# A perceiver layer with a mixture of experts on one core: three pieces of the shared network behind the first expert tile, one behind the last

## The chip, the core and the metric

The kernel runs on one core of one Trainium2 chip. The metric is the device time of one execution in microseconds. A core has TensorE (PE in the profile, its weight loads PEld), VectorE (DVE), ScalarE (ACT), GpSimd (POOL), SyncE (SP, which here only issues transfers) and 16 DMA engines. Each engine works through its own list in order; semaphores join the lists.

## The reference, cut to what matters

```python
x = x + xattn(layernorm(x), ctx, ctx)      # causal attention, 16 heads, x is (2, 512, 512)
x = x + attn(layernorm(x))                 # a gated linear recurrence
x = x + ffn(layernorm(x))                  # below; 1024 tokens, H=512, I=1024, E=32
# ffn:
shared_out = (silu(x @ shared_gate_w) * (x @ shared_up_w)) @ shared_down_w
logits = x @ gate_w; expert = argmax(logits); xs = x * sigmoid(max(logits))
sorted_x = xs[argsort(expert)]
d = (silu(sorted_x @ gate[e]) * (sorted_x @ up[e])) @ down[e]   # each token by its own expert e
return shared_out + d[inverse of the sort]
```

All is float32. One expert has three matrices of 2 MB; 32 experts are 201 MB, against 6 MB for the shared network.

## The kernel before, in words

Three stages follow each other: attention, recurrence, and the expert stage, which fills the second half of the span and is the one that the change touches.

**Expert tiles.** The experts are ordered by how many tokens they drew, and TILES lists 34 tiles of 64 or 32 token rows in a fixed order of 32 places; places 0 to 31 are experts, two of them with two tiles. For tile n TensorE does four steps: gate(n) and up(n) (both recorded at L1466), hidden_transposed(n) (L1472) and down(n) (L1481). Between them ScalarE takes silu (L618), VectorE multiplies (L1093) and copies the transposed product (L1100), ScalarE copies the result out (L634) and issues its stores to ys_sorted (L637). In TensorE's list the order is gate(n+1), hidden_transposed(n), up(n+1), down(n), then the fillers of tile n, and after tile 0 also rows_transposed(1) (L1457), which needs the second group of token rows xe. GpSimd loads xe (L436) from xs_sorted, after its eight scatters into xs_sorted (L427) have landed.

**Weights.** The list of SP loads each expert's gate, up and down matrix (in_rg, in_ru, in_rd, all at L356) into one of two places in SBUF (ring). The load for place p waits until the tiles of place p-2 have used the matrix that it overwrites: LAST[p-2] is the last tile of that place. The down matrix of place 1 (and everything behind it on SP) waits for the eight scatters too.

**The shared network** is cut into 32 pieces, called units: four quarters of 256 tokens by eight chunks of 128 hidden columns. Unit m on TensorE is shared_part(m) (16 matmuls, L1395) and shared_down(m) (4 matmuls, L1381); between them ScalarE takes silu (L611) and VectorE multiplies (L1011). EARLY units go ahead of tile 0, PER_TILE[n] units follow tile n (fillers), and TRAIL units follow the last tile (TRAILING):

```python
FILLED = [EARLY + sum(PER_TILE[:n]) for n in range(len(TILES) + 1)]
TRAILING = range(FILLED[-1], len(UNITS_SH))
```

As a filler, unit m does shared_down(m-1) and then shared_part(m); so shared_down(m-1) of a second filler must wait for ScalarE and VectorE. A trailing unit does shared_part(m) first and shared_down(m-1) after it. ScalarE, VectorE and TensorE walk over fillers(n) and TRAILING in the same order.

**The end.** When all stores of tile results have landed, GpSimd gathers the rows of the eight token tiles back (L452, in the order 0, 3, 1, 4, 2, 5, 6, 7) into fin, then adds the residual, which holds the shared result, to tiles 0, 1, 2, 6 and 7 (L460). VectorE, behind its last unit, adds it to tiles 3, 4 and 5 (L1128), and then adds the last quarter's sums from PSUM to tiles 6 and 7 (L1132), each after GpSimd's add to that tile. SP stores tile by tile in the order 0, 3, 1, 4, 2, 5, 6, 7 (L396).

Of the kernel before, what the change touches and what calls it, by code (L numbers as in the profile page):

```python
# [49 lines left out]
def perceiver_layer(nc, x, ctxT, Wq, Wk, Wv, Wo, WinT, WoutT, WpT, gate_w, sg, su, sd, rg, ru, rd,  # L50
# [10 lines left out]
    with ExitStack() as ctx:  # L61
# [212 lines left out]
        CHUNKS = I // P  # L274
        UNITS_SH = [(quarter, c) for quarter in range(NT // 2) for c in range(CHUNKS)]

        EARLY, TRAIL = 1, 3
        PER_TILE = [1, 0, 2, 2, 1, 0, 0, 0, 2, 2, 1, 0, 0, 0, 1, 0, 1, 0, 1, 1, 0, 1, 0, 1, 1, 1, 2, 1, 2, 1, 2, 1, 0, 0]
        FILLED = [EARLY + sum(PER_TILE[:n]) for n in range(len(TILES) + 1)]
        assert FILLED[-1] + TRAIL == len(UNITS_SH)  # L280

# [1338 lines left out]
```

How the kernel before makes its waits and increments, by code:

```python
        @block.sync  # L299
# [10 lines left out]
            sp.dma_start(wk_s, rows_of(Wk, D)).then_inc(ld_wk, 16)  # L310
            sp.dma_start(cT, rows_of(ctxT, TOK)).then_inc(ld_ctx, 16)
            sp.dma_start(wq_s, rows_of(Wq, D)).then_inc(ld_wq, 16)
            sp.dma_start(wv_s, rows_of(Wv, D)).then_inc(ld_wv, 16)
            sp.dma_start(wo_s, rows_of(Wo, D)).then_inc(ld_wo, 16)
            sp.dma_start(gw[:, :, :], rows_of(gate_w, E)).then_inc(ld_gw, 16)
            for u in range(len(UNITS)):
                for i, name in enumerate("kq"):
                    sp.wait_ge(kq_lo, 2 * u + i + 1)
                    if u >= 2:
                        sp.wait_ge(at_s, PER_UNIT * (u - 1))
                    for part, sfx in enumerate(("hi", "lo")):
                        sp.dma_start(kq_parts[u % 2, i, part, :, :, :].rearrange("h d n -> (h d) n"),
                                     parts[f"{name}_{sfx}"].bitcast(f32)).then_inc(kq_st, 16)
                    sp.wait_ge(kq_st, 32 * (2 * u + i + 1))
                    dst = (kst, qst)[i][u % 2]
                    for g in range(4):
                        part = g % 2 if i == 0 else g // 2
# [2 lines left out]
                if u == 1:  # L333
                    sp.wait_ge(zeroed, 1)
                    for t in range(SLOTS // P):
# [3 lines left out]
                        sp.dma_start(ys_sorted[t * P:(t + 1) * P, :], zero[:, :]).then_inc(ys_filled, 16)  # L340
            sp.wait_ge(kq_mm, 2 * len(UNITS))
            sp.dma_start(wp_s, rows_of(WpT, 3 * NCH)).then_inc(ld_rec, 16)
```

## Time and profile before

| | us |
|---|---|
| median of 3 runs | 1020.41 (1018.38 to 1020.77) |
| the profiled execution | 1019.16 |
| its span, first to last instruction | 1017.5 |
| TensorE busy | 904.0 (89%) |
| VectorE busy | 379.9 (37%) |
| ScalarE busy | 279.5 (27%) |
| GpSimd busy | 39.6 (4%) |
| queue of SP (weights and stores) | 259.55 MB |

Busy shares are means over stages with different limits. In the 40 slices of the page TensorE is nearly full in the expert stage, and so are the 16 DMA engines from about 540 us on (9 tenths or more, about 425 GB/s), so neither row alone says which of them sets the end.

### The profile page before, as it was taken

Reading aid. Unit: us, or ns where it says so; the run is one execution under the profiler, and the core shown is the slowest. Engines: PE = TensorE matmul, PEld = TensorE weight load, DVE = VectorE, ACT = ScalarE, POOL = GpSimd, SP = SyncE. Lnnn points to the kernel's source line nnn. Section 1 sums busy time; section 2 is a strip of 40 time slices with the busy share of each in tenths; the row PEclk is TensorE's granted clock in tenths of the full one; section 3 lists DMA queues with packets and bytes.
Section 4 is the critical chain, followed back from the end, with each engine's and each line's share of the span. In section 5 each row is a group of like instructions: output and inputs, shape, how many; then the busy total and the mean of one; then the engine's idle time right before and its main releaser. Section 6 shows DMA issues by size and latency. Waiting matters only on the chain.

```text
span 1017.5 us, 15222 instructions
## 1 busy us (share of the span) xinstructions
PE 904.0 (89%) x6184; PEld 511.7 (50%) x6184; DVE 379.9 (37%) x815; ACT 279.5 (27%) x581; POOL 39.6 (4%) x50
## 2 busy tenths in 40 slices
PE   5986869989879999978868999999999999998995
PEld 4733435555554444434635655654444544665673
DVE  1715647778883455667701011111010010011114
ACT  2513424455552765571400010010101000000000
POOL 0000000000000000000030000000000000000005
PEclk9997979999999999989988999999999999999998
DMA  9161944444645000046189999999999999999975
GB/s 371 73 168 41 364 123 125 125 125 125 187 164 230 1 1 1 0 165 248 59 342 423 429 425 376 426 429 373 429 427 427 426 428 426 428 427 426 424 314 167
DMA packets 45016, 271.32 MB, mean 267 GB/s; under 512 B 6160, under 2 KB 10768, under 8 KB 30992
## 3 DMA queue, kind: packets, MB, share of 16 engines
q1 hardware_dynamic: 36752, 259.55, 64.7%
q0 software_dynamic: 2240, 7.34, 2.0%
q10 hardware_dynamic: 5952, 3.41, 1.1%
q8 instruction: 51, 0.84, 0.3%
q14 instruction: 21, 0.17, 0.0%
HBM read 246.17 MB, written 24.12 MB: 266 GB/s over the span
## 4 chain that ended last, share of the span: by engine, by line
PE 53%; DMA 18%; DVE 15%; ACT 6%; SPq 4%; issue 3%; POOL 1%; DVEq 0%; POOLq 0%; ACTq 0%
DMA ring<-in_ru 13%; PE ps L1466 12%; PE ps L1395 8%; PE ps L1481 7%; PE ps L1186 5%; PE ps L1160 5%; PE ps L1381 4%; PE ps L1143 2%; PE ps L1259 2%; PE ps L1275 2%; DMA qst<-kq_parts 2%; PE ps L1246 2%; DMA kq_parts<-q_lo 1%; SPq L337 1%; DVE mx L828 1%
## 5 line engine op out<-in xcount | busy, mean ns | idle before, releaser
L1466 PE MATMUL ps<-ring,xeT 128*32 128x256 f32 (+1 forms) x1600 | 196.7, 471 | 13.0 <-DMA ring<-in_ru 8.5
L1466 PEld LDWEIGHTS ps<-ring,xeT 128*32 128x32 f32 (+1 forms) x1600 | 70.5, 122 | 110.0 <-issue 82.4
L1395 PE MATMUL ps<-xT,w_shared 128*128 128x256 f32 x512 | 116.0, 380 | 0.0
L1395 PEld LDWEIGHTS ps<-xT,w_shared 128*128 128x128 f32 x512 | 97.3, 190 | 25.9 <-issue 14.0
L1481 PE MATMUL ps<-ring,heT 128*32 128x128 f32 (+1 forms) x1600 | 97.2, 313 | 0.5 <-DVE heT L1100 0.5
L1011 DVE TENSOR_TENSOR rows<-zero,ps 128x256 f32<-128x256 f32 x32 | 13.5, 421 | 211.2 <-ACT zero L611 211.2
L1160 PE MATMUL ps<-xT,wp_s 128*128 128x512 f32 x192 | 83.3, 593 | 0.8 <-ACT xT L487 0.8
L1481 PEld LDWEIGHTS ps<-ring,heT 128*32 128x32 f32 (+1 forms) x1600 | 68.7, 121 | 29.7 <-issue 9.1
L526 ACT ACTIVATE pr<-ps,nmx 128x128 f32<-128x128 f32 (+3 forms) x128 | 66.3, 525 | 53.1 <-DVE nmx L829 53.1
L1246 PE MATMUL ps<-kst,qst 128*128 128x128 f32 (+3 forms) x128 | 58.8, 519 | 21.5 <-DMA qst<-kq_parts 14.8
L828 DVE TENSOR_REDUCE mx<-ps 128x2 f32<-128x256 f32 (+3 forms) x64 | 52.6, 822 | 54.9 <-PE ps L1249 54.8
L1100 DVE COPY heT<-ps 128x512 f32<-128x512 f32 (+1 forms) x34 | 19.3, 566 | 133.6 <-PE ps L1472 133.6
L1381 PE MATMUL ps<-w_shared,rows 128*128 128x512 f32 x128 | 62.9, 615 | 6.5 <-DVE rows L1011 6.5
L1160 PEld LDWEIGHTS ps<-xT,wp_s 128*128 128x128 f32 x192 | 36.5, 190 | 46.4 <-issue 46.4
L611 ACT ACTIVATE zero<-ps 128x256 f32<-128x256 f32 x32 | 12.3, 383 | 160.6 <-PE ps L1395 160.5
L1259 PE MATMUL ps<-consts,pr 128*128 128x128 f32 x320 | 50.3, 284 | 6.2 <-DVE pT L847 5.2
L634 ACT COPY ye<-ps 128x256 f32<-128x256 f32 (+1 forms) x34 | 10.9, 322 | 150.8 <-PE ps L1481 150.8
L1093 DVE TENSOR_TENSOR he<-ge,ps 128x512 f32<-128x512 f32 (+1 forms) x34 | 19.1, 563 | 87.0 <-PE ps L1466 87.0
L536 ACT COPY pT<-ps 128x128 f32<-128x128 f32 (+3 forms) x64 | 27.2, 425 | 78.0 <-PE ps L1259 78.0
L1246 PEld LDWEIGHTS ps<-kst,qst 128*128 128x128 f32 x128 | 27.0, 212 | 37.8 <-DMA qst<-kq_parts 18.3
L837 DVE TENSOR_SCALAR pr<-pr,rsum 128x128 f32<-128x128 f32 (+3 forms) x128 | 43.7, 384 | 2.3
L618 ACT ACTIVATE ge<-ps 128x512 f32<-128x512 f32 (+1 forms) x34 | 16.9, 497 | 90.9 <-PE ps L1466 90.9
(198 smaller groups left out, 1015.5 us busy)
## 6 DMA issues: line engine op xcount, KB each, us to landing
ring<-in_rg SPq DMA_DIRECT2D x32, 2048.0 KB, 15.9
ring<-in_ru SPq DMA_DIRECT2D x32, 2048.0 KB, 20.8
ring<-in_rd SPq DMA_DIRECT2D x32, 2048.0 KB, 12.3
kst<-kq_parts SPq DMA_DIRECT2D x32, 256.0 KB, 4.4
qst<-kq_parts SPq DMA_DIRECT2D x32, 256.0 KB, 4.3
xs_sorted<-zero SPq DMA_DIRECT2D x22, 256.0 KB, 5.2
wp_s<-in_WpT SPq DMA_DIRECT2D x1, 3072.0 KB, 13.6
xe<-xs_sorted POOLq DMA_DIRECT2D x12, 256.0 KB, 8.4
```

The source lines that it names most:

```text
L526: nc.scalar.activation(pr[v % 4][:, h, 0:n], ps[:, 2 * (v % 2) + h, 0:n], ACT.Exp, bias=nmx[:, v % 3, h:h + 1], scale=HD ** -0.5, accum_ou ...
L536: nc.scalar.copy(pT[v % 4][:, 0, 0:n], ps[:, 4, 0:n]).then_inc(at_ev0, 1)
L828: step(nc.vector.tensor_reduce(mx[:, v % 3, :], ps[:, 2 * (v % 2):2 * (v % 2) + 2, 0:n], AX.X, ALU.max))
L837: last = nc.vector.tensor_scalar(pr[v % 4][:, h, 0:n], pr[v % 4][:, h, 0:n], rsum[:, v % 3, h:h + 1], None, ALU.mult)
L1160: last = mm(dst, lhs(k), rhs(k), start=(k == 0), stop=(k == chunks - 1))
L1186: last = mm(ps[:, 7, :], w[:, c, k * P:(k + 1) * P], src[:, c, b * T:(b + 1) * T], start=(c == 0), stop=(c == KD - 1))
L1246: mm(ps[:, bank, 0:n], qst[u % 2][:, 2 * hp + h, q * P:(q + 1) * P], kst[u % 2][:, 2 * hp + h, 0:n], start=True, stop=True)
L1259: last = mm(ps[:, 4 + h, c * P:(c + 1) * P], pr[v % 4][:, h, c * P:(c + 1) * P], ident, start=True, stop=True, is_transpose=True)
L1381: last = mm(ps[:, t, :], hsT[m % 2][:, t * P:(t + 1) * P], w_down(w_shared)[:, c, :], start=(c == 0), stop=(c == CHUNKS - 1))
L1395: last = mm(ps[:, up_bank(m), 256 * half:256 * half + 256], w[:, k, c * P:(c + 1) * P], xT[:, k, tokens], start=(k == 0), stop=(k == KD - 1))
L1466: last = mm(ps[g * size:(g + 1) * size, bank, 0:width], xeT[:, k, r:r + size], w[:, k, g * width:(g + 1) * width], start=(k == 0), stop=(k ...
L1481: last = mm(ps[g * size:(g + 1) * size, Y_BANK, 0:width], heT[:, block, part * size:(part + 1) * size], w[:, c, g * width:(g + 1) * width] ...
```

## The change

One unit becomes three in the entry of tile 0, and TRAIL falls from three to one. The sum stays 32. Units 2 and 3 now run behind tile 0; each later filler is the same number of units as before at the same place, with numbers higher by two; behind the last tile only unit 31 is left.

```diff
-        EARLY, TRAIL = 1, 3
-        PER_TILE = [1, 0, 2, 2, 1, 0, 0, 0, 2, 2, 1, 0, 0, 0, 1, 0, 1, 0, 1, 1, 0, 1, 0, 1, 1, 1, 2, 1, 2, 1, 2, 1, 0, 0]
+        EARLY, TRAIL = 1, 1
+        PER_TILE = [3, 0, 2, 2, 1, 0, 0, 0, 2, 2, 1, 0, 0, 0, 1, 0, 1, 0, 1, 1, 0, 1, 0, 1, 1, 1, 2, 1, 2, 1, 2, 1, 0, 0]
         FILLED = [EARLY + sum(PER_TILE[:n]) for n in range(len(TILES) + 1)]
         assert FILLED[-1] + TRAIL == len(UNITS_SH)
```

## Rows read from the trace of the kernel before

**Rows 1.** Chain of work that ended last: start us, duration us, what.

```profile
717.71 20.84 DMA ring<-in_ru
...
987.59 1.95 PE ps L1481 x64
...
1004.92 5.64 DVE fin L1128 x2
```

**Rows 2.** Windows: stretch, length, busy per engine (x), TensorE clock, DMA share, GB/s.

```profile
620.00:630.00 10.00, 10.00 (x170) 6.17 (x166) 1.35 (x4) 0.76 (x2) 0.00 (x0) 1.00 0.79 301
...
707.00:983.00 276.00, 264.21 (x2018) 148.11 (x2014) 31.11 (x57) 26.13 (x61) 2.68 (x5) 0.99 1.01 427
```

**Rows 3.** Timeline of TensorE: start us, duration us, what, idle before.

```profile
517.80 1.98 PE L1381 MATMUL ps<-w_shared,rows 128*128 128x512 f32 x4
...
532.40 1.12 PE L1457 MATMUL ps<-consts,xe 128*128 128x128 f32 x4 [9.16 <-DMA xe<-xs_sorted]
534.19 3.64 PE L1466 MATMUL ps<-ring,xeT 128*32 128x256 f32 x32 [0.68 <-ACT xeT L626]
...
544.34 1.93 PE L1466 MATMUL ps<-ring,xeT 128*32 128x256 f32 x32
...
549.18 3.36 PE L1466 MATMUL ps<-ring,xeT 128*32 128x256 f32 x32 [2.54 <-DMA ring<-in_ru]
```

**Rows 4.** The same timeline, where the same kinds of work run later.

```profile
560.59 1.99 PE L1381 MATMUL ps<-w_shared,rows 128*128 128x512 f32 x4 [0.93 <-DVE rows L1011]
...
565.96 1.93 PE L1466 MATMUL ps<-ring,xeT 128*32 128x256 f32 x32
...
568.19 1.93 PE L1466 MATMUL ps<-ring,xeT 128*32 128x256 f32 x32
...
616.84 1.93 PE L1466 MATMUL ps<-ring,xeT 128*32 128x256 f32 x32
...
624.76 1.93 PE L1466 MATMUL ps<-ring,xeT 128*32 128x256 f32 x32
```

**Rows 5.** The same timeline: two later waits for a weight transfer.

```profile
846.96 3.65 PE L1466 MATMUL ps<-ring,xeT 128*64 128x512 f32 x16 [1.44 <-DMA ring<-in_ru]
...
923.15 2.68 PE L1466 MATMUL ps<-ring,xeT 128*32 128x256 f32 x32 [2.09 <-DMA ring<-in_ru]
```

**Rows 6.** SP's timeline, with TensorE's use; the landing line belongs to the issue above.

```profile
612.75 0.33 SPq L356 DMA_DIRECT2D ring<-in_ru  x1
DMA to landing us min/median/max: 12.6/12.6/12.6
...
626.99 1.93 PE L1466 MATMUL ps<-ring,xeT 128*32 128x256 f32 x32
...
704.38 0.33 SPq L356 DMA_DIRECT2D ring<-in_rd  x1
...
975.55 0.33 SPq L356 DMA_DIRECT2D ring<-in_rd  x1
DMA to landing us min/median/max: 11.8/11.8/11.8
```

**Rows 7.** GpSimd's timeline at the end; the landing line belongs to the issue above.

```profile
995.77 1.00 POOL L452 DMA_INDIRECT fin<-ys_sorted,slot  x1 [157.88 <-issue]
...
1002.12 0.95 POOL L452 DMA_INDIRECT fin<-ys_sorted,slot  x1 [0.30 <-issue]
DMA to landing us min/median/max: 3.6/3.6/3.6
...
1004.62 0.95 POOL L452 DMA_INDIRECT fin<-ys_sorted,slot  x1 [0.30 <-issue]
1005.59 6.13 POOL L460 TENSOR_TENSOR fin<-fin,xres 128x512 f32<-128x512 f32 x5
```

**Rows 8.** VectorE's adds by line (ns min/median/max, first and last start), its timeline, stores of L396.

```profile
L1128 DVE TENSOR_TENSOR fin<-fin,xres x3: 679/692/6742, 1004.9 to 1012.2; 128x512 f32<-128x512 f32 x3
...
1012.79 1.27 DVE L1132 TENSOR_TENSOR fin<-fin,ps 128x512 f32<-128x512 f32 x2
...
DMA to landing us min/median/max: 2.0/2.4/2.9
```

## The prediction, made before the changed kernel ran

> **What bounds the kernel now.** I read the chain of waits first. In the expert stage it goes back and forth between TensorE and transfers of an expert's up matrix; the longest of these pieces are of the kind of the 20.84 us from 717.71 [rows 1]. So I asked the windows when the transfers are the limit. From 707 to 983 us the 16 DMA engines are full (share 1.01, 427 GB/s), while in 620 to 630 the share is 0.79 [rows 2]. The stream is idle there, and once more just before 704.38, when SP issues a load that had waited for TensorE's down step [rows 6]. Hence three parts: TensorE sets the pace from 549.18 to 704.38, since no row of its timeline between these waits for a weight; the stream sets it from 704.38 to the last down matrix, issued at 975.55 and landed 11.8 us later, at 987.4 [rows 6], which its matmuls use at 987.59 [rows 1]; the gather and the last adds set it from there. The timeline of TensorE tells what is ahead of 549.18: 9.16 us idle until 532.40, for the token rows, then 2.54 us idle until the up matrix of tile 3 lands [rows 3].
>
> The end needs care. The chain passes through the trailing units and VectorE's adds at 1004.92 [rows 1], which looks as if the units set the end. But GpSimd begins its gathers at 995.77, once the stores of the last tile's result have landed, and runs its adds back to back from 1005.59 to 1011.72 [rows 7]. It waits for no unit, for the third quarter was complete long before. VectorE's last two adds need GpSimd's. Two chains end nearly together, and the change shortens one of them.
>
> **The gap behind tile 0.** Unit 1 begins at 517.80 [rows 3]. A second unit in the same place begins with a wait of 0.93 us for the product of the one before: 560.59 less 0.93 is where the first has ended, and to the next step a unit takes 565.96 - 560.59 = 5.37 us [rows 4]. The pitch is 5.37 + 1.0 = 6.37 us (0.93 and the modelled overlap of the ends). Units 2 and 3 begin at 524.17 and 530.54, and TensorE is free at 535.91. Before, it could go on at 532.40: two units (12.7 us) are longer than the 9.16 us of the gap, and the excess is 3.5 us. Against that, what follows ran slowly. The granted clock was half from shortly before 532: 32 matmuls of gate(2) took 3.64 us at 534.19 where the same 32 take 1.93 [rows 3, 4]. With TensorE busy in the gap I take full clock: four transposes 0.6, the wait for ScalarE's copy 0.68 (a dependency, so kept), gate(2) at 537.25, and from there gate, transposes, up and down as from 616.84 to 624.76, 7.92 us [rows 4], so gate(3) begins at 545.17. That is 0.83 later than 544.34 [rows 3]. The idle time before 549.18 falls from 2.54 to 1.7 us, and the end doesn't feel it: the up matrix of tile 3 hides it. That transfer starts after the scatters and before any of this, so its landing is unchanged. If the cover of 1.7 us were gone, every further microsecond would go to the end, as TensorE sets the pace behind 549.18.
>
> **Others in the gap.** ScalarE gets two silus and VectorE two products, in time where both are idle; the copies for tile 1 stand behind them on VectorE, and are wanted only at 539. GpSimd's load of the third token group waits for the transposes at 536, some 2.7 us later, and is wanted by rows_transposed(2) behind tile 4, tens of us later. On SP nothing moves, but the down matrix of place 3, which waits for down(1), and two loads behind it go out 0.8 us later, near 545.1; the stream has queued work until 549.1. All cost nothing. The adds at the quarters' ends come at other tiles, in the shade of a shared_part each.
>
> **From 549.18 on.** up(3) took 3.36 us there, against 1.93 for the same at full clock [rows 3, 4]: the clock had fallen to half once more, in the 2.54 us of idle time. Which idle time does that? After 1.44 us the matmuls ran at full speed (3.65 for the 64-row form), after 2.09 they did not (2.68 against 1.93) [rows 5, 4]. The 1.7 of the changed kernel lies between them. By the ends: it gains 1.43, or nothing, or it loses up to 0.3, since a slow stretch may fall wholly into busy time. I take 1.43, as 1.7 is a little nearer to 1.44, and keep the other. Does it reach the end? The load with the least cover that doesn't move is the one issued at 612.75, landed 12.6 later at 625.35 and used at 626.99 [rows 6]: 1.6 us, just enough. Behind it the stream restarts with TensorE, so the issue at 704.38, the full stream and the landing at 987.4 all come 1.43 earlier.
>
> **The end.** Two units leave it, 10.7 us of TensorE (2 x 5.37), with their silus and products. The gathers are not touched. VectorE now waits for them: tiles 3 and 4 are added at about 1001 and 1003 (all in times of the old trace), tile 5 from 1002.12 + 3.6 = 1005.7. But at 1005.59 GpSimd has begun its adds. Before, an add of VectorE caught there took 6.74 us instead of 0.69, until all five adds of GpSimd were over [rows 7, 8]. I take the same for tile 5: it ends near 1012.3, where before the add of tile 4 ended. Then tiles 6 and 7 follow; one add less is in the line, 0.6 us (1.27 - 0.68 [rows 8]). Five stores had left in one bunch, and the last of them took 2.9 us to land against 2.0 for the first [rows 8]; now three do, which I put at 2.3, another 0.6. Together 1.2, with the ends 0.6 (stores as late as before) and 2.3 (tile 5 slips through, below). VectorE's adds of tiles 3 and 4 run beside the gathers' issue; the add at 1004.92 ran beside the one at 1004.62, which kept its 0.95 [rows 7], so I price that at 0, and at 1.4 (two adds of 0.69) at worst.
>
> On such a meeting the Trainium skill has a rule (SBUF — State Buffer, Who interferes with whom): an add of VectorE with both inputs in SBUF and a GpSimd instruction that reads SBUF exclude each other, whichever issued first keeps the port for its whole instruction, and the order of issue decides who waits. The trace agrees that they exclude each other, but VectorE's add, issued before 1005.59, waited for five instructions of GpSimd. By the rule the add of tile 5 would wait for one of them, and the sum would be the rival "slips through"; by the row it is the 1.2.
>
> **Sum.** -1.43 - 1.2 = -2.6 us: 1019.16 becomes 1016.5 for an execution like the profiled one. The median of the runs is 1.25 above that execution, so the median goes from 1020.41 to 1017.8. That is 0.26%, inside the 0.3% (3.1 us) that a measurement can just tell from no change.
>
> **Rivals.**
> (a) The clock falls again in the 1.7 us before 549.18. For it: 2.09 was enough once. Then only the end gains: -1.2, 1019.2.
> (b) Tile 5 slips through between GpSimd's adds. Then tile 7 is bound by GpSimd's last add at 1011.7: it ends at 1012.4 instead of 1014.06, and its store lands 0.6 sooner, 2.3 in all; -3.7 with the clock, 1016.7. Against it: the 6.74 [rows 8].
> (c) The trailing units set the end, as the chain's order suggests: -10.7, 1009.7. Against it: the start at 995.77 and GpSimd's adds.
> (d) Slower: TensorE runs a unit in the gap at half clock, since there are waits of 0.93 us between the units. One unit at half rate costs 5.4 more; less the cover of 1.7 it is 3.7 on the path, less 1.2 at the end: +2.5, 1022.9; with both units slow +7.8, 1028.2. It decides as soon as TensorE reaches gate(3) later than 545.2 + 1.7 + 2.6 (or 1.2, if the clock falls again). Against it: behind the wait of 0.93 at 560.59 the next steps ran at full clock [rows 4].
> (e) The change doesn't do what it says: TensorE's work goes into the gap but the stream, full from 707 on, takes back each gain, and GpSimd's adds end as before: 0, 1020.4. For it: the end is tied to the stream; against it: the stream starts earlier.
>
> **How the numbers follow.** Forecast 46%, (a) 27%, (b) 10%, (c) 2%, (d) 5%, (e) 10%. Medians of three scatter by about 1 us here, so about a third of the forecast case, nearly all of (b) and (c), and little of (a) read as faster by over 0.3%: 0.15 + 0.09 + 0.02 + 0.02 = 0.28. Slower are most of (d) and a little of (e) and (a): 0.07. The rest, 0.65, is within 0.3%. The range 1015.6 to 1020.8 takes in the forecast, (a), (b) and (e), and leaves out (c), most of (d) and the tails.
>
> **What the profile after will show.** Right: L1381 at about 524.2 and 530.5, the transposes (L1457) near 536 with no idle time for a DMA before them and 0.6 long, up(3) again at 549.2, now 1.9 long; the issue of 704.38 at 702.9; the last down matrix used near 986.2; gathers from 994.3; L1128 in three pieces, the last one long. Wrong in step one if L1457 begins after 537; in the clock if up(3) takes over 3 us; in the carry if the last down matrix still lands at 987.4; in the end if L1128 has no long member. The forecast falls altogether if the gathers begin much earlier than 994 or later than 997.

## The result, and the profile after

| | before | after |
|---|---|---|
| median, us | 1019.39 (4 runs, 1017.74 to 1020.77) | 1012.50 (4 runs, 1012.33 to 1014.76) |
| the profiled execution | 1019.16 | 1014.76 |
| its span | 1017.5 | 1013.1 |

Ratio 0.9938, 95% interval 0.9915 to 0.9961. I had forecast 1017.8, within 0.3%. What was measured was 6.9 us, below the range of 1015.6 to 1020.8. Thirty-six more runs on two chips, below, gave 1 to 2 us instead, with medians inside the range.

The gap behind tile 0 in the profile after, in TensorE's timeline (start, duration, what, idle before); it answers to [rows 3]:

```profile
517.21 1.98 PE L1381 MATMUL ps<-w_shared,rows 128*128 128x512 f32 x4
519.03 3.62 PE L1395 MATMUL ps<-xT,w_shared 128*128 128x256 f32 x16
523.57 1.98 PE L1381 MATMUL ps<-w_shared,rows 128*128 128x512 f32 x4 [0.93 <-DVE rows L1011]
...
529.94 1.98 PE L1381 MATMUL ps<-w_shared,rows 128*128 128x512 f32 x4 [0.93 <-DVE rows L1011]
...
535.21 0.60 PE L1457 MATMUL ps<-consts,xe 128*128 128x128 f32 x4
536.49 1.93 PE L1466 MATMUL ps<-ring,xeT 128*32 128x256 f32 x32 [0.68 <-ACT xeT L626]
...
544.41 1.94 PE L1466 MATMUL ps<-ring,xeT 128*32 128x256 f32 x32
...
547.24 1.94 PE L1466 MATMUL ps<-ring,xeT 128*32 128x256 f32 x32 [0.53 <-DMA ring<-in_ru]
```

The units stand 6.36 and 6.37 us apart, the transposes have no wait for token rows, gate(2) and up(3) take 1.93 and 1.94 us. But the last wait is 0.53 us where 1.7 was forecast. Tile 0 began at 499.73 before and 499.13 here. Counted from there the up matrix of tile 3 landed 49.41 us behind it before and 48.07 here: this transfer was 1.3 us early.

One row shows that the lead met the stream on its way. It is up(9), with no wait before the change:

```profile
624.48 1.94 PE L1466 MATMUL ps<-ring,xeT 128*32 128x256 f32 x32 [0.78 <-DMA ring<-in_ru]
```

The windows show the stream fuller in 620 to 630 than in [rows 2] (share 0.99, not 0.79; the columns are those of rows 2), and full behind it as before:

```profile
620.00:630.00 10.00, 9.22 (x149) 5.54 (x146) 0.85 (x2) 1.02 (x3) 0.00 (x0) 1.00 0.99 394
705.00:980.00 275.00, 262.34 (x2016) 147.24 (x2014) 31.53 (x58) 26.30 (x61) 2.68 (x5) 1.00 1.01 427
```

The end, first SP's issue that was at 704.38 [rows 6] and the last down step, then GpSimd and VectorE, which answer to [rows 7, 8]:

```profile
701.87 0.33 SPq L356 DMA_DIRECT2D ring<-in_rd  x1
```
```profile
985.03 2.10 PE L1481 MATMUL ps<-ring,heT 128*32 128x128 f32 x64 [0.89 <-DMA ring<-in_rd]
987.05 3.72 PE L1395 MATMUL ps<-xT,w_shared 128*128 128x256 f32 x16
990.61 3.60 PE L1381 MATMUL ps<-w_shared,rows 128*128 128x512 f32 x8
```
```profile
992.38 1.00 POOL L452 DMA_INDIRECT fin<-ys_sorted,slot  x1 [156.82 <-issue]
...
997.46 1.26 POOL L452 DMA_INDIRECT fin<-ys_sorted,slot  x1 [0.30 <-issue]
...
1002.62 6.13 POOL L460 TENSOR_TENSOR fin<-fin,xres 128x512 f32<-128x512 f32 x5
```
```profile
997.21 0.69 DVE L1128 TENSOR_TENSOR fin<-fin,xres 128x512 f32<-128x512 f32 x1 [5.56 <-DMA fin<-ys_sorted,slot]
999.85 0.69 DVE L1128 TENSOR_TENSOR fin<-fin,xres 128x512 f32<-128x512 f32 x1 [1.95 <-DMA fin<-ys_sorted,slot]
1002.68 6.63 DVE L1128 TENSOR_TENSOR fin<-fin,xres 128x512 f32<-128x512 f32 x1 [2.13 <-DMA fin<-ys_sorted,slot]
1009.23 1.27 DVE L1132 TENSOR_TENSOR fin<-fin,ps 128x512 f32<-128x512 f32 x2
```

TensorE has finished at 994.2, long before GpSimd's last gather. VectorE's adds come in three pieces, and the third is held while GpSimd does its five. The gathers begin at 992.38, 1.9 us ahead of the 994.3 that I had forecast, which by my own sign ("much earlier than 994") says that more had moved than the forecast had.

**Where the 6.9 us are.** Between the two profiled executions there are 4.4: 0.6 ahead of tile 0 (its first matmuls, gate(0)), where nothing was changed; 1.9 from there to the landing of the last down matrix (487.67 against 485.81 us behind the start of tile 0); 1.9 from that landing to the end (30.05 against 28.18). The other 2.5 are no part of the profiles: the median of after lies 2.26 below its profiled execution, that of before 0.23 above its own.

### The profile page after: what moved, and what is told of

Same layout as the page of the kernel before. It is cut to its first block, busy times and chain, and to the rows that moved or that the text cites. A ratio compares the mean times of both kernels' runs of the same rounds, so it can differ in the third digit from the quotient of the medians.

```text
span 1013.1 us, 15222 instructions
## 1 busy us (share of the span) xinstructions
PE 898.9 (89%) x6184; PEld 510.2 (50%) x6184; DVE 380.5 (38%) x815; ACT 279.4 (28%) x581; POOL 40.0 (4%) x50
## 4 chain that ended last, share of the span: by engine, by line
PE 45%; DMA 26%; DVE 14%; ACT 6%; SPq 4%; issue 3%; POOL 1%; ACTq 0%; DVEq 0%; POOLq 0%
DMA ring<-in_ru 19%; PE ps L1466 10%; PE ps L1481 6%; PE ps L1395 5%; PE ps L1186 5%; PE ps L1160 5%; PE ps L1381 3%; PE ps L1143 2%; PE ps L1259 2%; PE ps L1275 2%; PE ps L1246 2%; DMA kq_parts<-q_lo 2%; DMA qst<-kq_parts 2%; SPq L337 1%; DVE mx L828 1%
## 5 line engine op out<-in xcount | busy, mean ns | idle before, releaser
L1466 PE MATMUL ps<-ring,xeT 128*32 128x256 f32 (+1 forms) x1600 | 192.8, 460 | 12.6 <-DMA ring<-in_ru 8.2
L634 ACT COPY ye<-ps 128x256 f32<-128x256 f32 (+1 forms) x34 | 10.9, 322 | 147.9 <-PE ps L1481 147.9
## 6 DMA issues: line engine op xcount, KB each, us to landing
ring<-in_rd SPq DMA_DIRECT2D x32, 2048.0 KB, 12.6
```

The source lines that it names most:

```text
L1466: last = mm(ps[g * size:(g + 1) * size, bank, 0:width], xeT[:, k, r:r + size], w[:, k, g * width:(g + 1) * width], start=(k == 0), stop=(k ...
```

## The experiments

Each ratio is against runs of the kernel before, taken beside it on the same chip: 29 (median 1017.11) for the first four experiments, 35 (1017.37) for the next four, both on one chip, and 35 (1018.52) for the last four, on another. Below, "from tile 0" is counted from the start of gate(0) in the profiled execution.

### The changed kernel again

> The changed kernel unchanged, for a tighter number and a second profile. Theory A (the change is worth what two profiled executions show, about 4.4 us: full clock at up(3), a weight stream that happened to start earlier, and the end; the 6.9 us between the medians of four runs is partly scatter): 3.5 to 5 us faster than before. Rival B (the change is really worth 6 to 7 us, and the profiled execution of it was an unlucky one, as its 1014.76 against 1012.33 to 1012.54 says): 6 to 7 us faster, and a profile near 1012.5.

> The changed kernel once more, next to the copy of before. Theory A: 1 to 2.5 us faster than before by the means, as in the first repeat, the end (gathers' start to last instruction) 20.7 us against 21.7. Rival B: 5 to 7 us faster.

> The changed kernel again, unchanged. If its first result (6.9 us below before) came of chance or of a chip, it is 1 to 2 us below before here, as in two repeats; from last down matrix to end 28.0 us; up(3) at full clock. If the first result is typical, it is 5 us or more below.

All three are the kernel after, without an edit.

| | median, us (12 runs each) | before | ratio, 95% interval |
|---|---|---|---|
| first | 1015.67 (1012.62 to 1018.88) | 1017.11 | 0.9992 [0.9978, 1.0007] |
| second | 1016.24 (1012.84 to 1018.16) | 1017.37 | 0.9988 [0.9972, 1.0004] |
| third, other chip | 1016.56 (1012.50 to 1018.99) | 1018.52 | 0.9984 [0.9959, 1.0009] |

Each interval reaches 1, so no set alone shows a gain. The three agree on 0.8 to 1.6 in a thousand, 1.1 to 2.0 us, where the first text had 3.5 to 5 in one theory and 6 to 7 in the other: both missed. Of 36 runs one is as fast as the three of 1012.33 to 1012.54 that made the first result's median. Single runs have a standard deviation of 1.8 us (first repeat) and 2.0 us (its 29 runs of before). So the 6.9 us are not the worth of the change.

### The filling alone

> The kernel before, with 58 matmuls (128x256, results unused, about 12.5 us) on TensorE behind tile 0's unit, ahead of the transposes; all 32 units where they were before. It keeps TensorE busy in the gap as two units do, and leaves three units at the end. Theory A: only the clock is gained, 1.4 us, and the end is as before: 1 to 2 us faster. Rival B (the gain comes from TensorE's clock and its order in the gap, and is most of the 6.9): 4 to 6 us faster. Rival C (the gain comes from the end): 0.

> The filling of the gap alone, with the right length: 29 matmul calls (58 instructions in the trace, 12.6 us) behind unit 1, results unused, all 32 units as before. The run with 58 calls kept TensorE 25.2 us and reached up(3) 10.9 us late. Theory A: TensorE gets to up(3) before its weights do, clock full there; the end is as before, 21.7 us from the gathers: 0 to 1.5 us faster than before. Rival B: 4 to 6 us faster.

The kernel before, with matmuls of no use in the gap behind tile 0, and none of the units moved:

```diff
+            BUSY = 58
...
+            def idle_work(count):
+                w = w_gate(w_shared)
+                for j in range(count):
+                    mm(ps[:, X_BANK, 0:256], w[:, j % KD, 0:P], xT[:, j % KD, 0:2 * P], start=True, stop=True)
...
+                    idle_work(BUSY)
```

BUSY is 58 in the first of the two runs and 29 in the second. A call was two matmuls, so that 58 calls were twice as long as I had meant. TensorE's timeline with 58:

```profile
523.63 25.20 PE L1502 MATMUL ps<-xT,w_shared 128*128 128x256 f32 x116
548.66 0.60 PE L1457 MATMUL ps<-consts,xe 128*128 128x128 f32 x4
...
560.09 1.93 PE L1466 MATMUL ps<-ring,xeT 128*32 128x256 f32 x32
```

There is no wait left before up(3), which begins 59.81 us from tile 0 (49.45 before). The last down matrix landed 10.9 us later than before, and the time was 1029.87 (1028.53 to 1031.42, 5 runs), ratio 1.0126 [1.0106, 1.0147]: 12.8 us slower. Nothing is taken back between up(3) and the end. With 29 calls, some 12.6 us, the length of two units, the time was 1017.38 (12 runs), ratio 0.9998 [0.9981, 1.0015]. The filling by itself is worth nothing that these runs can tell, and costs nothing.

### The end alone, and half of the change

> The kernel before with the gap untouched (one unit behind tile 0), and with one unit behind the last tile instead of three: two of the 32 units, chunks 5 and 6 of the last quarter, are left out altogether. Theory A: the last tile's weights arrive as before, so only VectorE's and the stores' part of the end is gained: 1 to 1.5 us faster. Rival C (the trailing units delay more than that, by ScalarE's issue of the last stores, by the gathers or by VectorE): 3 to 5 us faster.

```diff
-        UNITS_SH = [(quarter, c) for quarter in range(NT // 2) for c in range(CHUNKS)]
+        UNITS_SH = [(quarter, c) for quarter in range(NT // 2) for c in range(CHUNKS) if (quarter, c) not in ((3, 5), (3, 6))]
-        EARLY, TRAIL = 1, 3
+        EARLY, TRAIL = 1, 1
```

The gap is that of before, and two units of the last quarter are left out of the computation. 1015.53 (1011.97 to 1020.45, 12 runs), ratio 0.9984 [0.9964, 1.0005]: these runs can't tell it from the whole change, nor from none. Its rows at up(3) are the surprise:

```profile
532.54 1.11 PE L1457 MATMUL ps<-consts,xe 128*128 128x128 f32 x4 [9.58 <-DMA xe<-xs_sorted]
534.33 3.64 PE L1466 MATMUL ps<-ring,xeT 128*32 128x256 f32 x32 [0.68 <-ACT xeT L626]
...
549.61 1.93 PE L1466 MATMUL ps<-ring,xeT 128*32 128x256 f32 x32 [2.53 <-DMA ring<-in_ru]
```

The gap is empty and gate(2) is slow, as before; the wait is 2.53 us, as before (2.54); yet up(3) runs at full clock.

> Half of the move: two units behind tile 0 and two behind the last. Unit 2 fills 6.4 of the 9.2 us of the gap, so TensorE still waits some 3 us for the token rows. Theory A: TensorE reaches up(3) about as early as before and waits for it again some 2.5 us, so the clock falls there and 1.4 us of the gain is missing; VectorE is free for the final adds in time: 0.5 to 1.5 us faster. Rival B: about half of the whole, 3 us. Rival C: 2 to 4 us from the end alone.

```diff
-        EARLY, TRAIL = 1, 3
-        PER_TILE = [1, 0, 2, 2, ...
+        EARLY, TRAIL = 1, 2
+        PER_TILE = [2, 0, 2, 2, ...
```

1016.66 (1012.20 to 1019.61, 12 runs), ratio 0.9989 [0.9973, 1.0005]. From first gather to end 20.82 us, the same as with one unit left behind: the second unit taken from the end brings nothing there.

### The kernel before, unchanged

> The kernel before, measured as if it were a changed one: it says how far apart two measurements of one kernel come out, and gives a second profile of it. Theory A (the first 6.9 us were mostly scatter between executions): within 1.5 us of before, single runs over a span of 6 to 8 us; in the profile, up(3) at full or at half clock as chance has it. Rival B (a kernel repeats within 0.3%, and the 6.9 us are real): all runs within 3 us.

1018.19 (1012.51 to 1020.88, 12 runs), ratio 0.9997 [0.9977, 1.0018]. Its profiled execution shows that the fall of the clock is not a property of the code. TensorE:

```profile
532.77 1.12 PE L1457 MATMUL ps<-consts,xe 128*128 128x128 f32 x4 [10.17 <-DMA xe<-xs_sorted]
...
549.17 1.93 PE L1466 MATMUL ps<-ring,xeT 128*32 128x256 f32 x32 [2.61 <-DMA ring<-in_ru]
```

The same code that took 3.36 us in [rows 3] takes 1.93 behind a still longer wait. And the end came out another way than in [rows 7, 8]; GpSimd and VectorE:

```profile
1003.98 6.13 POOL L460 TENSOR_TENSOR fin<-fin,xres 128x512 f32<-128x512 f32 x5
```
```profile
1003.66 8.21 DVE L1128 TENSOR_TENSOR fin<-fin,xres 128x512 f32<-128x512 f32 x3 [0.51 <-issue]
1011.79 1.27 DVE L1132 TENSOR_TENSOR fin<-fin,ps 128x512 f32<-128x512 f32 x2
```

L1132 begins 1.7 us behind GpSimd's last add (1003.98 + 6.13 = 1010.11); in the trace of before it was 1.1, and in after 0.5. First gather to end is 23.08 us here and 21.68 there. The trace says why. In [rows 8] VectorE's first add, at 1004.92, is over before GpSimd begins at 1005.59, and the second is caught. Here the first begins only 0.32 us ahead of GpSimd's adds and is caught itself, with the row of that add alone (ns):

```profile
L1128 DVE TENSOR_TENSOR fin<-fin,xres x1: 7002/7002/7002, 1003.7 to 1003.7; 128x512 f32<-128x512 f32 x1
```

So one more add of VectorE stands behind GpSimd's five (0.6 us), and seven stores instead of five leave in one bunch, since that of tile 3, the second in SP's order, waits too (from the end of L1132 to the end of the kernel 4.17 us, not 3.39).

### A fourth unit in the gap

> The changed kernel with a fourth piece in the gap behind tile 0 and one fewer behind place 30 (the transfers set the pace there). Theory: in the gap TensorE had 0.5 us of cover left before up(3), so a further piece of 6.4 us makes up(3) begin 5.8 us later than 48.1 to 49.9 us behind the start of tile 0; 1.1 us of that is taken up at up(9), which waited 1.12 us for its weights in the changed kernel; the last down matrix lands and the kernel ends 4.7 to 5.8 us later: near 1020.5 by the repeats of the changed kernel. Rival: the stream, full for half of the stage, takes it back, and the time stays at 1015 to 1016.

```diff
-        PER_TILE = [3, 0, 2, 2, 1, 0, ... 2, 1, 2, 1, 2, 1, 0, 0]
+        PER_TILE = [4, 0, 2, 2, 1, 0, ... 2, 1, 2, 1, 1, 1, 0, 0]
```

1023.10 (1020.43 to 1024.56, 12 runs), ratio 1.0041 [1.0020, 1.0062], and 6.5 us above the changed kernel on the same chip. That is a little over the 4.7 to 5.8 expected, and it did not come by the way expected. up(3) began 53.88 us from tile 0, only 3.9 later than in the changed kernel there (49.95), since that had 2.37 us of wait to give. The rest came from SP, whose timeline reads, first with four units, then with three:

```profile
526.39 0.49 SPq L356 DMA_DIRECT2D ring<-in_ru  x1
551.87 0.33 SPq L356 DMA_DIRECT2D ring<-in_rd  x1
552.95 0.34 SPq L356 DMA_DIRECT2D ring<-in_rg  x1
```
```profile
528.05 0.43 SPq L356 DMA_DIRECT2D ring<-in_ru  x1
547.21 0.33 SPq L356 DMA_DIRECT2D ring<-in_rd  x1
548.30 0.34 SPq L356 DMA_DIRECT2D ring<-in_rg  x1
```

The down matrix of place 3 waits for down(1), which now ends a unit later, and all later loads stand behind it on SP: the issue is 51.76 us from tile 0, against 45.39. The stream had run dry. The windows, again with four and then with three (the share of the DMA engines is the last column but one):

```profile
548.00:553.00 5.00, 5.00 (x61) 3.02 (x60) 2.98 (x21) 0.37 (x1) 0.00 (x0) 1.00 0.22 42
```
```profile
546.00:551.00 5.00, 3.40 (x46) 1.63 (x42) 1.13 (x5) 0.76 (x2) 0.00 (x0) 1.00 0.99 401
```

TensorE pays for it at up(9), where the changed kernel on that chip has no wait, and the sum of 6.1 us stays to the last down matrix (493.07 against 486.98 from tile 0). The kernel with 58 calls waits at the same place, 1.48 us.

```profile
632.50 1.72 PE L1466 MATMUL ps<-ring,xeT 128*32 128x256 f32 x28 [2.06 <-DMA ring<-in_ru]
```

### All eight last adds on VectorE

> The changed kernel, with all eight final adds on VectorE, each as its gather lands, and the last quarter's sums added to the residual before; GpSimd only gathers. Theory A (behind the gathers the end is set by GpSimd's five adds of 1.25 us and VectorE's add that they hold up): the last gather lands 12.5 us after the first starts, one add 0.7, one store 2.1: 15.4 us instead of 20.7, 5 us faster than the changed kernel, 6 to 7 faster than before. Rival (the stores or the gathers set the end): at most 2 us faster than the changed kernel.

> The changed kernel with all eight final adds on VectorE, again. Theory: 3.7 us below before as in its first run, first gather to end 17.7 us. Rival: that run was lucky by 2 us, and it is 1.5 to 2.5 us below before.

> The kernel before (three pieces behind the last tile), with all eight final adds on VectorE and the last quarter's sums added to xres first. Theory: once GpSimd's adds are gone, the trailing pieces bound the end, since VectorE can't begin the sum of the last quarter before they are done (about 1004.6 in the trace of before, 8.8 us behind the first gather), and 1.3 us for each half, the adds of 0.7 and a store of 2.0 follow: first gather to end near 19.9 us, against 21.7 before and 17.7 in the kernel after with the same edit; the time 1.8 us below the kernel before. Rival: the trailing pieces still don't bind, and first gather to end is 17.7 as in the changed kernel with this edit.

```diff
# GpSimd: its five adds are gone
-                nc.gpsimd.tensor_tensor(fin[t], fin[t], xres[:, t, :], ALU.add).then_inc(fin_pool, 1)
# VectorE, behind its last unit: the last quarter's sums go to xres first
+                xt = xres[:, NT - 2 + t, :]
+                nc.vector.tensor_tensor(xt, xt, ps[:, t, :], ALU.add).then_inc(sh_x, 1)
...
+            for t in (0, 3, 1, 4, 2, 5, 6, 7):
+                dve.wait_ge(gat[t], 16)
+                nc.vector.tensor_tensor(fin[t], fin[t], xres[:, t, :], ALU.add).then_inc(fin_add, 1)
```

| | median, us (12 runs each) | ratio, 95% interval | first gather to end |
|---|---|---|---|
| after, with the edit | 1014.31 (1009.15 to 1016.80) | 0.9963 [0.9946, 0.9980] | 17.67 |
| the same, other chip | 1013.12 (1006.81 to 1014.00) | 0.9941 [0.9917, 0.9964] | 18.45 |
| before, with the edit, other chip | 1016.46 (1011.48 to 1021.08) | 0.9980 [0.9955, 1.0005] | 20.47 |

The first two rows beat both kernels: by 3.1 and 5.4 us against before, and by 1.9 and 3.4 against the changed kernel measured beside them; the third is not clear of its kernel before. VectorE in the first row's run and GpSimd beside it:

```profile
993.06 1.28 DVE L1122 TENSOR_TENSOR xres<-xres,ps 128x512 f32<-128x512 f32 x2 [2.60 <-PE ps L1375]
...
997.55 0.69 DVE L1126 TENSOR_TENSOR fin<-fin,xres 128x512 f32<-128x512 f32 x1 [1.05 <-DMA fin<-ys_sorted,slot]
...
1005.45 0.69 DVE L1126 TENSOR_TENSOR fin<-fin,xres 128x512 f32<-128x512 f32 x1 [0.51 <-DMA fin<-ys_sorted,slot]
```
```profile
996.20 1.12 POOL L451 DMA_INDIRECT fin<-ys_sorted,slot  x1 [0.30 <-issue]
997.63 1.44 POOL L451 DMA_INDIRECT fin<-ys_sorted,slot  x1 [0.30 <-issue]
999.38 0.95 POOL L451 DMA_INDIRECT fin<-ys_sorted,slot  x1 [0.30 <-issue]
```

No add is long any more, and all but two begin behind a wait for their gather. The gain is well short of the 5 us over the changed kernel that the first text had, and first gather to end is 17.7 where it had 15.4. In that profile the last gather began 9.7 us behind the first (8.9 in [rows 7]) and took 4.8 us to land (3.6 for the one there), so 2.0 of the missing 2.3 us are in the gathers. With three units left behind, the units do bind:

```profile
1008.78 1.28 DVE L1122 TENSOR_TENSOR xres<-xres,ps 128x512 f32<-128x512 f32 x2 [2.60 <-PE ps L1375]
1010.10 4.90 DVE L1126 TENSOR_TENSOR fin<-fin,xres 128x512 f32<-128x512 f32 x8
```

The first sum waits for TensorE, and the eight adds then run back to back without a wait for a gather. First gather to end is 20.5 where the text had 19.9, and its rival (17.7) is out. Once GpSimd's adds are out of the way, rival (c) holds in part: taking the two units off the end is worth 2.0 to 2.8 us by first gather to end.

## Why the prediction was wrong

Its range missed the first result, by 3.1 us at the low end. The sum of -2.6 lies near what the repeats give: mean of 24 repeats on the first chip 1015.95 against 1017.45 for the 64 runs of before taken beside them, -1.5 (by the scatter of these runs, within about 0.8); on the other chip 1016.38 against 1018.41, -2.0 (within about 1.6).

**The step that failed is the scatter.** I wrote "Medians of three scatter by about 1 us here", from three runs within 2.4 us. Single runs in fact have a standard deviation of 1.6 to 3.1 us in every set of 12 or more but one (1.3, four units in the gap) and range over up to 9.9 us, so a median of four is uncertain by about 1 us and a difference of two such medians by about 1.5. In the fourteen profiled executions the start of tile 0 alone lies between 494.7 and 501.8 us, and nothing ahead of it was changed; in the two at these ends 5.4 of the 7.1 us are there already when the router's matmuls (L1416) begin, behind attention and recurrence. Even so, 6.9 measured against some 1.6 by the repeats is over three times that uncertainty. Another chip, a quieter session or chance would each do; the chip of the first result isn't known, and this stays open.

The same step placed the forecast. 1017.8 is 2.6 below 1020.41, a median of three. The 29, 35 and 35 later runs of before have medians of 1017.11, 1017.37 and 1018.52, so the starting point was 2 to 3 us high, and the repeats of the changed kernel (1015.67, 1016.24, 1016.56) lie in the lower part of a range that three runs had placed and sized. That they lie inside is partly its width of 5.2 us.

**The clock was taken as a function of the wait; it isn't.** I sorted waits of 1.44, 1.7 and 2.09 us by whether the clock fell. In the profiles, the wait before up(3), and the time from the start of up(3) to the next unit (up(3) and down(3) together), which is 3.6 us at full clock:

```
gap as before            before 2.54 / 5.04   copy 2.61 / 3.61   end alone 2.53 / 3.61   adds moved 2.54 / 4.97
two units in the gap     2.66 / 5.28
three units in the gap   after 0.53 / 3.62    repeats 2.37 / 3.62, 2.27 / 3.61, 2.37 / 3.61
                         adds moved 2.37 / 5.28, 2.43 / 3.61
```

up(3) alone would mislead. In the first run of after with the adds moved it took 2.39 us, only 0.46 too long, but the slow stretch went on through down(3), 1.28 too long; the first row is that kernel, the second the first repeat of after:

```profile
547.08 3.21 PE L1475 MATMUL ps<-ring,heT 128*32 128x128 f32 x64
```
```profile
549.02 1.93 PE L1481 MATMUL ps<-ring,heT 128*32 128x128 f32 x64
```

The granted clock there was 0.58 from 547.0 to 550.2. So, with the gap of before, a wait of about 2.5 us left the clock up twice and cost 1.4 us twice; with two units in the gap it cost 1.7 once in one; with three, once in six, behind a wait of 2.37 us that did nothing in two others. In means that is 0.7 against 0.3, so the term is worth about 0.4 and not 1.43, on ten executions only. The prediction had the late fall as its worst case ("it loses up to 0.3", 1.7 for 1.43), and priced the whole term as if one trace had settled when it comes. From tile 0 the last down matrix landed after 487.6, 487.2, 487.2 and 488.0 us with the gap of before, and after 485.9, 487.1, 487.7, 486.9, 489.2 and 486.8 with three units: 0.3 us sooner in the mean, which fits 0.4 and not 1.43.

The filling alone measured 0 (interval -1.9 to +1.5), which allows it too. What does follow from the filled gap is full clock at gate(2), behind it: 1.93 us in all nine profiles with three units or more, or with matmuls of no use, and 3.6 in all four with the gap of before; but the wait for the up matrix swallows that. Rival (a), which has the fall follow from the length of the wait, is no better.

**The cover.** "Its landing is unchanged" failed in the profiled execution: the up matrix landed 1.3 us sooner from tile 0, since the scatters ahead of it had (23.95 against 22.49 us). In the three repeats it landed at 49.8 to 49.9 us, and the wait before up(3) was 2.3 to 2.4 us where I had 1.7. It was luck, about 1.3 of the profiled 4.4 us.

**The carry.** Right in the main for a delay: 58 calls made up(3) 10.4 us late and the last landing 10.9. A lead is partly taken back: against before, up(3) ended 2.8 us sooner in after (1.34 from the landing, 1.43 from the clock), and up(9) began 1.9 sooner (125.35 against 127.26 from tile 0), since its matrix came no sooner than that. I had reasoned that the cover of 1.6 us at up(9) would just do for 1.43; for 2.8 it did not. Behind up(9) the 1.9 stayed. I had also read the last down matrix of before, landed at 987.4, as what its matmuls at 987.59 waited for. Its row says otherwise:

```profile
987.59 1.95 PE L1481 MATMUL ps<-ring,heT 128*32 128x128 f32 x64 [0.52 <-DVE heT L1100]
```

The matrix was there, and VectorE's copy, done at 987.5, came last. TensorE and the stream end that stretch within 0.2 us of each other in before, while in after the same step waits 0.89 us for the matrix. A lead of the stream alone, beyond that 0.2, would not have carried to the end of that execution.

**What costs nothing.** That the down matrix of place 3 leaves 0.8 us later at no cost was right for three units: it left 44.53 us from tile 0 in before, 45.20 in the copy, 45.39 in after and in the third repeat, and the up matrix ahead of it landed 48.1 to 50.0. But I named its cover (the stream's queued work) and no price for its end. The fourth unit shows it: the stream dries up, and 2.1 us come on top of TensorE's 3.9. Rival (d) put a unit at half clock into the gap and charged what is over the cover one for one. No unit there ran at half clock in any profile, but its price was too low: a delay behind the cover can cost more than one for one, since SP's loads are held by the same delay (6.1 for 3.9 with four units, 10.9 for 10.4 with 58 calls).

**The end.** The mechanism was right: the third add caught behind GpSimd's five, 6.63 us long; tile 5 did not slip through (b), in after or in any of the five other profiles with one unit behind (6.49 to 6.83). From first gather to end 21.68 became 20.74, -0.94 for -1.2. By its terms: the add less in line 0.59 (forecast 0.6), the smaller bunch of stores 0.77 (forecast 0.6), and GpSimd's adds 0.42 later from the first gather (10.24 against 9.82), which I had priced at 0 with a worst case of 1.4: the gathers at 997.46 and 1000.27, which began inside an add of VectorE, took 1.26 and 1.10 us, the others 0.94 to 1.00. The gather at 1004.62 [rows 7], from which I had the 0, had begun 0.30 us ahead of the add; the section on what was not expected has the rest.

What I did not see in one trace is that the kernel before has two ends. First gather to end was 21.68 and 21.67 in two executions, and 23.08 and 23.06 in two others (the copy and the 29 calls). The traces show the condition: in all four VectorE's first add begins 17.33 us behind the last down step, since the units stand between them, while GpSimd's adds begin 9.8 us behind the first gather, and that gather comes 6.9 to 8.4 us behind the down step. Where VectorE's first add led GpSimd's by 0.67 or 0.87 us it got through and the end was the short one; where it led by 0.32, or came 0.61 behind, it was caught and the end was the long one. So the units did bear on the end of before in two of four executions, which neither the forecast nor rival (c) had. With one unit left behind, VectorE is early in any case, and it was 20.73 to 20.83 in all six. Against the mean of before, 22.37, the end gains 1.6 and not 0.94.

The gathers themselves begin 7.0 to 8.6 us behind the last landing over all fourteen profiles; after had 7.44 and before 8.37, the remaining 0.9 of the profiled 1.87. ScalarE's issue of the last four stores of results, which they wait for, took 2.98 us in before and 2.03 in after; it took 2.77 with the end alone, where one unit is left behind, and 1.74 with the 29 calls, where three are, so I take this part for chance.

**The sum, remade.** End 1.6, clock 0.4 in the mean: about 2, with 1.5 and 2.0 measured. The agreement is within the scatter and proves neither term. Rival (c), 10.7 us from the end, is out: half of the change ends as the whole does, and the whole gives 1.6 there. Rival (e) is out for losses (58 calls) and open for gains of half a microsecond, which no run here can tell.

The Trainium skill's rule (SBUF — State Buffer, Who interferes with whom) says that issue order decides, and that the engine that issued first keeps the port for one instruction. The runs agree that both engines' adds exclude each other, and not on the share: in the eleven profiles with five adds on GpSimd, VectorE's caught add took 6.1 to 7.0 us, until all five were over, and in the copy of before it did so though it had begun 0.32 us ahead of the first of them. Here the measurement decides.

## What to carry to other kernels

Before forecasting, look for how far single runs lie apart, and over what stretch: where the stages that the change doesn't touch end anywhere within 7 us from one execution to the next, a profile against a profile can't price a change of 2, and neither can three or four runs. A half clock behind one wait in one trace is an event and not a price; it wants several profiles of the unchanged kernel, and its cost is read to the end of the slow stretch and not from the first step alone. Where two engines meet at the end, look which instruction gets in ahead by less than its own length: such a meeting has two outcomes. When filling an idle gap, look beside the engine's own cover at what its later steps release (here SP's next load): the fill is free only until the queue behind that release runs dry.

## What was not expected of the hardware

A gather that GpSimd issues while an add of VectorE with both inputs in SBUF (0.69 us) is running takes longer, and by the same rule in every row: by what is left of the add, less 0.13 us or so. In after 0.44 us were left at 997.46 and 0.27 at 1000.27, and the gathers took 1.26 and 1.10 us instead of 0.95; in the first kernel with all adds on VectorE 0.61 were left at 997.63, and it took 1.44. An add that begins behind the start of the gather costs it nothing: those at 1004.62 in [rows 7] and at 999.02 in after kept 0.95 and 0.94. This holds for every such meeting in the twelve profiles that have one, 21 gathers that began inside an add among them; why it is so, no run here shows. Where the units keep VectorE's adds behind the gathers (before, with all adds on VectorE) seven of the eight gathers took 0.95 to 0.97 us. Moving the adds still shortened the end from 20.8 to 17.7 us and, in the second run, 18.5.
